# Experts of a mixture layer in 128-token blocks, with the weights as the moving operand from two resident slots

**Trace summary.** How to read it: one execution, slowest core, us unless ns; L and a number is a source line. 1 busy time by engine, 2 the same in 40 slices (tenths; PEclk the granted TensorE clock), 3 DMA queues, 4 the chain that set the end, 5 groups by cost and what they waited for, 6 DMA issues and landing times. The chain is left out here.

```text
span 1984.7 us, 26872 instructions
## 1 busy us (share of the span) xinstructions
PE 1459.2 (74%) x8930; PEld 1331.7 (67%) x8930; DVE 983.9 (50%) x1526; ACT 727.9 (37%) x1336; POOL 657.6 (33%) x525
## 2 busy tenths in 40 slices
PE   1799994056839946755788649689887999999930
PEld 0799994022329935655677549689887999999920
DVE  3850100099982245542555434366644578876413
ACT  1222210077821135442466411344443455455300
POOL 0257777731000012110112100233564445545333
PEclk9999997567559977866787869799988999999965
DMA  4033421031000021110132431455554688886426
GB/s 132 28 110 82 125 79 40 9 128 41 0 0 1 1 67 27 35 30 1 50 88 74 101 88 50 161 214 207 199 180 165 248 274 273 275 280 244 166 84 198
DMA packets 74694, 225.98 MB, mean 114 GB/s; under 512 B 32797, under 2 KB 42135, under 8 KB 62987
## 3 DMA queue, kind: packets, MB, share of 16 engines
q1 hardware_dynamic: 51959, 159.23, 24.7%
q0 software_dynamic: 21376, 62.12, 9.7%
q10 hardware_dynamic: 1300, 3.84, 0.5%
HBM read 176.14 MB, written 48.80 MB: 113 GB/s over the span
## 5 line engine op out<-in xcount | busy, mean ns | idle before, releaser
L1739 POOL TENSOR_TENSOR lo_d<-raw_d,hi_d 128x2304 fp32r<-128x2304 f32 x27 | 158.9, 5886 | 280.0 <-ACT hi_d L1880 280.0
L549 POOL DMA_INDIRECT edges<-set_pair,set_row x160 | 199.4, 1247 | 61.1 <-issue 43.7
L751 PE MATMUL bank<-hot_dst,hot_src 128*125 128x418 bf16 x288 | 108.4, 508 | 125.1 <-DVE hot_dst L645 123.7
L751 PEld LDWEIGHTS bank<-hot_dst,hot_src 128*125 128x125 bf16 x288 | 48.2, 167 | 185.3 <-DVE hot_dst L645 152.0
L98 PE MATMUL bank<-hi_d,unit_h_hi 128*128 128x384 f32 x324 | 120.7, 372 | 46.8 <-DVE y_f L1961 38.7
L98 PE MATMUL bank<-unit_hi,hi_g 128*128 128x256 f32 x486 | 138.7, 285 | 3.0 <-DVE unit_lo L1935 3.0
L99 PE MATMUL bank<-unit_lo,hi_g 128*128 128x256 f32 x486 | 138.3, 285 | 0.0
L100 PE MATMUL bank<-unit_hi,lo_g 128*128 128x256 f32 x486 | 138.3, 285 | 0.0
L98 PE MATMUL bank<-unit_hi,hi_u 128*128 128x256 f32 x486 | 137.6, 283 | 0.0
L99 PE MATMUL bank<-unit_lo,hi_u 128*128 128x256 f32 x486 | 137.6, 283 | 0.0
L100 PE MATMUL bank<-unit_hi,lo_u 128*128 128x256 f32 x486 | 137.6, 283 | 0.0
(11 more groups left out here) (306 smaller groups left out, 4341.4 us busy)
## 6 DMA issues: line engine op xcount, KB each, us to landing
staging<-in_experts SPq DMA_DIRECT2D x27, 1152.0 KB, 9.1
raw_u<-in_experts SPq DMA_DIRECT2D x27, 1152.0 KB, 5.1
raw_d<-in_experts SPq DMA_DIRECT2D x27, 1152.0 KB, 6.8
y<-y_f POOLq DMA_DIRECT2D x54, 384.0 KB, 6.6
raw<-in_w_pieces SPq DMA_DIRECT2D x8, 1152.0 KB, 21.8
hv<-stage SPq DMA_DIRECT2D x4, 1875.0 KB
qk<-stage SPq DMA_DIRECT2D x4, 1875.0 KB
shared_rows<-y POOLq DMA_DIRECT2D x20, 375.0 KB, 10.4
```

The lines of the kernel that those rows point to most:

```text
L549: pool.indirect_dma_start(m["edges"], bass.IndirectOffsetOnAxis(ap=set_row[at][:, u:u + 1], axis=0), set_pair[at][:, u, :], None).then_inc ...
L751: last = pe.matmul(banks[v][0:TP, 0:CH], hot_src[q][:], hot_dst[q][:], start=(u == 0), stop=(u == U - 1))
L1739: pool.tensor_tensor(w_lo["d"][:], raw["d"][:], f32(w_hi["d"][:]), ALU.subtract).then_inc(lo_r["d"], 1)
```

**Starting point.**

- time, three runs: 1987.3, 1986.95, 1985.16 us, median 1986.95
- span of the profiled execution: 1984.7 us (that execution belongs to a separate profiled run; the times beside it are of unprofiled ones)
- busy share: PE 74%, DVE 50%, ACT 37%, POOL 33%
- DMA: 225.98 MB, read 176.14, written 48.80
- first gate product of the experts, last up product: starts at 1278.0, at 1884.4 us
- last products of TensorE: near 1911 us, which makes the expert products 633 us long
- `combine`: from there to the end

**Reference program.**

```python
x = x + _L0_gnn_ref(xn, edge_index, ...) + _L0_mix_ref(xn[None], ...)[0]
x = x + _L0_ffn_ref(_layernorm(x)[None], ...)[0]

# _L0_ffn_ref
scores = softmax(x @ gate_w.T)
_, topk_idx = top_k(scores, 2)
topk_w = take_along_axis(scores, topk_idx, axis=-1)
topk_w = topk_w / (topk_w.sum(axis=-1, keepdims=True) + 1e-08)
# an expert: down(silu(x @ gate.T) * (x @ up.T)), gate and up 384x768, down 768x384
out = sum(shared experts) / 2 + sum over the two chosen of topk_w * expert(x)
```

**Patch.** The expert phase works in blocks: 20 of 125 tokens for the shared experts and 27 (the worst case) of 128 slots for the routed ones. In all three products the tokens are the stationary operand and 384 columns of weights the moving one; the hidden rows are transposed between up and down. The split weights of two experts lie in SBUF, an even and an odd slot; each expert is loaded once and (but for the first) split by GpSimd, high part and rest. TensorE reads from registers which slot and which expert's turn a block has. The normed tokens stay in SBUF (`late`) instead of going to DRAM; the shared blocks are transposed from there and their results added to `x1` straight from PSUM. GpSimd scatters the tokens' whole rows to their sorted places in DRAM (`xs`, zeroed during the projections), and SyncE loads a block's 128 rows plainly. The routing weights are applied in `combine`.

```diff
-UT = 256
-NR = (T * TOPK + NE * (UT - 1)) // UT
-NU = NR + NS * SU
+NR = (T * TOPK + NE * (P - 1)) // P
+NBLK = NS * NT + NR
+WM = KB * HC
...
+            "xs": dram("xs", [NR * P, C]),
...
+            m["late"] = keep("late", [P, NT * C], F32, side="right")
...
             for n in range(2, NPIECE + 2):
+                if n == 4:
+                    sp.wait_ge(zero_set, 1)
+                    sp.dma_start(m["xs"].rearrange("(b p) c -> p b c", p=P),
+                                 zeros[:].unsqueeze(1).broadcast_to([P, NR, C])).then_inc(xs_zeroed, 16)
...
+    def send(self, pool):
+        m = self.m
         pool.wait_ge(self.rows_r, 1)
-        for u in us:
-            pool.indirect_dma_start(self.m["slots"], bass.IndirectOffsetOnAxis(ap=self.s["row"][:, u:u + 1], axis=0),
-                                    self.pair[:, u, :], None).then_inc(self.sent, 16)
-
-    def fetch(self, pool):
-
-        pool.wait_ge(self.sent, 16 * TJ)
-        pool.dma_start(self.m["slot_table"][:, SCOLS:UCOLS, :].rearrange("p c k -> p (c k)"),
-                       self.m["slots"].rearrange("(p c) k -> p (c k)", p=P)).then_inc(self.table_in, 16)
-        pool.wait_ge(self.table_in, 16)
+        for u in range(TJ):
+            i = u // TOPK
+            pool.indirect_dma_start(m["xs"], bass.IndirectOffsetOnAxis(ap=m["slot_of"][:, u:u + 1], axis=0),
+                                    m["late"][0:TP, i * C:(i + 1) * C], None).then_inc(self.sent, 16)
...
+    G, U, TB, HT, DB = banks[0], banks[1], banks[2:4], banks[4], banks[5:7]
+    late, slot_of = m["late"], m["slot_of"]
     with ExitStack() as ctx:
+        w_hi = keep("hi_w", [P, 2 * 3 * WM], F32R, ctx)
+        w_lo = keep("lo_w", [P, 2 * 3 * WM], F32R, ctx)
+        x_hi = [keep(f"block_hi{i}", [P, KB, P], F32R, ctx) for i in range(2)]
+        x_lo = [keep(f"block_lo{i}", [P, KB, P], F32R, ctx) for i in range(2)]
+        act_f = keep("act_f", [P, I], F32, ctx)
+        h_f = keep("h_f", [P, I], F32, ctx)
+        h_hi = keep("block_h_hi", [P, IB, P], F32R, ctx)
+        h_lo = keep("block_h_lo", [P, IB, P], F32R, ctx)
+        raw = [m["staging"][:], late[:, 0:WM], late[:, WM:2 * WM]]
+        x_in = [late[:, 2 * WM + i * C:2 * WM + (i + 1) * C] for i in range(2)]
+        y_f = [late[:, 2 * WM + (2 + i) * C:2 * WM + (3 + i) * C] for i in range(2)]
...
+            for k in (1, 2):
+                sp.wait_ge(w_r[k - 1], 1)
+                sp.dma_start(raw[0], a["experts"][k, NE]).then_inc(staged, 16)
+            for n in range(NSH, NBLK + 2):
+                if n < NBLK:
+                    b = n - NSH
+                    if b == 0:
+                        sp.wait_ge(routing.sent, 16 * TJ)
+                    sp.wait_ge(x_turned, 2 * (NSH if b < 2 else n - 1))
+                    sp.dma_start(x_in[b % 2], m["xs"][b * P:(b + 1) * P, :]).then_inc(x_in_r[b % 2], 16)
+                if n >= NSH + 2:
+                    b = n - 2 - NSH
+                    sp.wait_ge(y_r, 2 * (n - 2) + 2)
+                    sp.dma_start(m["y"][b * P:(b + 1) * P, :], y_f[b % 2]).then_inc(y_stored[b % 2], 16)
+            for v in range(2):
+                sp.wait_ge(y_stored[v], 16 * len(range(v, NR, 2)))
...
+            def split(o, k, at):
+                c = ((o % 2) * 3 + k) * WM
+                pool.tensor_copy(w_hi[:, c:c + WM], raw[at]).then_inc(first_hi[k], 1)
+                pool.wait_ge(first_hi[k], o + 1)
+                pool.tensor_tensor(w_lo[:, c:c + WM], raw[at], f32(w_hi[:, c:c + WM]), ALU.subtract
+                                   ).then_inc(w_r[k], 1)
+                pool.wait_ge(w_r[k], o + 1)
+            loads = [0, 0, 0]
+            def load(o, k, at):
+                loads[at] += 1
+                if o < NS:
+                    pool.dma_start(raw[at], a["experts"][k, NE + o]).then_inc(raw_in[at], 16)
+                else:
+                    e = pool.value_load(m["turn_expert"][0:1, o - NS:o - NS + 1], min_val=0, max_val=NE - 1)
+                    pool.dma_start(raw[at], a["experts"][k, bass.ds(e, 1), :, :].rearrange("a p c -> (a p) c")
+                                   ).then_inc(raw_in[at], 16)
+            def slot_free(o, k):
+                if o < 4:
+                    upto = NT * (o - 1)
+                else:
+                    upto = pool.value_load(m["blocks_upto"][0:1, o - 4:o - 3], min_val=NSH, max_val=NBLK)
+                if k == 2:
+                    wait_alone(pool, d_done, upto * 2, m["passed"])
+                else:
+                    wait_alone(pool, (g_done, u_done)[k], upto, m["passed"])
+            pool.wait_ge(w_r[2], 1)
+            load(1, 0, 0)
+            for k in range(3):
+                pool.wait_ge(raw_in[0], 16 * loads[0])
+                split(1, k, 0)
+                if k < 2:
+                    load(1, k + 1, 0)
+            routing.send(pool)
+            load(2, 0, 0)
+            for k in range(3):
+                pool.wait_ge(raw_in[0], 16 * loads[0])
+                slot_free(2, k)
+                split(2, k, 0)
+                if k < 2:
+                    load(2, k + 1, 0)
+            load(3, 0, 0)
+            pool.wait_ge(routing.sent, 16 * TJ)
+            pool.wait_ge(x_turned, 2 * NSH)
+            load(3, 1, 1)
+            load(3, 2, 2)
+            for o in range(3, NS + NE):
+                for k in range(3):
+                    pool.wait_ge(raw_in[k], 16 * loads[k])
+                    slot_free(o, k)
+                    split(o, k, k)
+                    if o + 1 < NS + NE:
+                        load(o + 1, k, k)
         @block.tensor
         def _(pe):
+            def turn_x(n):
+                r = rows_of(n)
+                if n >= NSH:
+                    pe.wait_ge(x_in_r[(n - NSH) % 2], 16 * ((n - NSH) // 2 + 1))
+                    at = x_in[(n - NSH) % 2]
+                else:
+                    at = late[0:TP, n % NT * C:(n % NT + 1) * C]
+                for h in range(2):
+                    if n:
+                        pe.wait_ge(x_lo_r, 2 * n - 1 + h)
+                    for b in range(3):
+                        k = 3 * h + b
+                        last = pe.transpose(TB[h][:, b * P:b * P + r], at[:, k * P:(k + 1) * P],
+                                            m["ident"][0:r, 0:r])
                     last.then_inc(x_turned, 1)
+            def into(n, k, bank, done, read, at, order):
+                r = rows_of(n)
+                if n:
+                    pe.wait_ge(read, n)
+                pe.wait_ge(w_r[k], order + 1)
+                for b in range(KB):
+                    if k == 0 and b % 3 == 0:
+                        pe.wait_ge(x_lo_r, 2 * n + 1 + b // 3)
+                    c = bass.ds(at + k * WM + b * HC, HC)
+                    last = three_products(pe, bank[0:r, 0:HC], x_hi[n % 2][:, b, 0:r], x_lo[n % 2][:, b, 0:r],
+                                          w_hi[:, c], w_lo[:, c], b, KB)
+                last.then_inc(done, 1)
+            def turn_h(n):
+                r = rows_of(n)
+                pe.wait_ge(h_r, n + 1)
+                if n:
+                    pe.wait_ge(h_lo_r, n)
                 for i in range(IB):
+                    last = pe.transpose(HT[:, i * P:i * P + r], h_f[0:r, i * P:(i + 1) * P], m["ident"][0:r, 0:r])
+                last.then_inc(h_turned, 1)
+            def down(n, at, order):
+                r = rows_of(n)
+                pe.wait_ge(w_r[2], order + 1)
+                pe.wait_ge(h_lo_r, n + 1)
+                for h in range(2):
+                    if n:
+                        pe.wait_ge(y_r, 2 * n - 1 + h)
                     for i in range(IB):
+                        c = bass.ds(at + 2 * WM + i * C + h * HC, HC)
+                        last = three_products(pe, DB[h][0:r, 0:HC], h_hi[:, i, 0:r], h_lo[:, i, 0:r],
+                                              w_hi[:, c], w_lo[:, c], i, IB)
                     last.then_inc(d_done, 1)
+            def weights_of(n):
+                if n < NSH:
+                    return n // NT * 3 * WM, n // NT
+                b = n - NSH
+                if b == 0:
+                    pe.wait_ge(routing.rows_r, 1)
+                at = pe.value_load(m["block_at"][0:1, b:b + 1], min_val=0, max_val=3 * WM)
+                order = pe.value_load(m["block_turn"][0:1, b:b + 1], min_val=0, max_val=NE - 1)
+                return at, order + NS
+            turn_x(0)
+            now, before = weights_of(0), None
+            for n in range(NBLK):
+                into(n, 0, G, g_done, silu_r, *now)
+                if n + 1 < NBLK:
+                    turn_x(n + 1)
+                into(n, 1, U, u_done, h_r, *now)
+                if n == 4:
+                    routing.group_sums(pe)
+                if n:
+                    down(n - 1, *before)
+                turn_h(n)
+                before = now
+                if n + 1 < NBLK:
+                    now = weights_of(n + 1)
```

(260 more changed lines are left out.)

234 lines of the change are left out of this document (63 added, 171 removed).

**Effect.** New time over old: 0.9597, so faster.

| | before | after |
|---|---|---|
| time, median | 1986.06 us (4 runs, 1984.2 to 1987.3) | 1906.7 us (4 runs, 1903.8 to 1908.38) |
| ratio | | 0.9597, 95% interval 0.9583 to 0.9611 |
| span of the profiled execution | 1984.7 us | 1902.2 us |
| DMA | 225.98 MB | 151.60 MB |
| first gate product of the experts | 1278.0 us | 1265.1 us |

A forecast was written before the change was run, and what follows sets the result against it. The prediction took TensorE to bound the kernel where the change acts. Its terms, 1987 - 139 (fewer slots) + 35 (start and routing) + 75 (row waits), gave 1958 us, range 1895 to 2020.

The forecast's parts named there:

- the main term: Expert phase: a slot costs the same, 47 blocks replace 27 x 2 halves, 494 us against 633, 139 us less.
- the start and routing: Expert phase: start, routing arithmetic on VectorE and first expert's weights through one staging buffer give an estimated 35 us back.
- the wait for the rows of the routed blocks: 27 routed blocks: late row loads stop TensorE some 3 us per block, 70 to 85 us in all, 75 summed.
- store and load: SyncE's queue in routed blocks: store of y and next row load need about 7 us from the down product's end.
- what bounds the phase: Expert phase: TensorE is the bound, busy 145.0 of 150 us at clock 1.00 in steady units.
- the steady block: Block of 128 slots: 54 matmuls of 384 columns, 9.3 us, plus nine transposes, 1.2 us: 10.5 us.
- The ways to slower: Routed blocks: TensorE held another 2 us each, lower clock, late GpSimd splits; about 2025 us; slower overall given 0.28.
- Register loads and computed weight addresses: TensorE, routed blocks: two register loads hidden by the row load; in the slower case, with addresses, another 2 us per block.
- GpSimd's splits: Per expert: subtraction 5.9 us, copy estimated 4 us; 30 us against about 40 us of blocks, just off the path.
- The zeroing of the sorted rows: During the projections: claimed to cost them up to 5 us.
- what the clock would take: Routed blocks: gaps lower TensorE's clock, 0.88 where busy 15.8 of 25 us; effect on the total left uncertain.

**Why the prediction was on the right side and too small.**

The direction and the main term, fewer slots at the same pace, were right. The forecast gain of 29 us was too small because three steps of the sum failed, all on the same side: the start and routing, put at 35 us, took 17; the wait for the rows of the routed blocks, put at 75 us, cost 63, since store and load do not add up to 7 us; and the two ends of the phase, put at nothing, gave 21 us.

**The main cause of the gain.** The expert phase works through 47 blocks of 128 slots (6,016) instead of 27 units of 256 (6,912), and a slot costs TensorE the same. In undisturbed blocks it is 10.41 us per 128 slots; a steady unit of the kernel before kept TensorE busy for 20.8 of its 21.3 us, 10.4 per 128 slots. That is 27 x 20.8 - 47 x 10.41 = 562 - 489 = 73 us of work less, just the seven blocks of padding that fall away. In the traces TensorE is busy 575.9 us from the first expert product to the last before and 511.7 after, 64 us less; by these two sums the time at the slower clock went from some 14 to 23 us. Its idle time in the phase, 57.4 us before and 61.2 after, has no share in the gain. With seven empty blocks put back the kernel took 1995.68 us, against 1988.48 us of the kernel before beside it: the whole gain of 79 us was gone. These blocks cost 89 us and not 73, mostly because they wait for their rows too. The rest of the gain are the two ends, below.

**The smaller block needs the other orientation.** Cutting the old kernel's unit to 128 slots alone made it 2174.2 us. Its gate and up products then move 128 columns and start every 0.11 us, where 256 took 0.12 and 384 take 0.17; so 108 of them per 128 slots are 12 us, and the unit takes 16.0. With the tokens stationary and 384 weight columns moving, 36 products do the same work in 6.2 us. By the Trainium skill, TensorE: Matmul & The Clock Gate, "Back-to-back issue gap", the spacing in a stream is set by weight load and matmul together, about 81 ns at 128 columns; the trace agrees that it doesn't follow the columns in proportion, but has 111 ns for these operands.

**Right: what bounds the phase, and the steady block.** The prediction took a block for 54 products every 0.172 us and 1.2 us of transposes, 10.5 us; it is 10.41 in the shared blocks. 494 us for 47 blocks is 489.

**Wrong in size: the wait for the rows of routed blocks.** The prediction saw that SyncE issues a block's rows only behind the store of an earlier y, and that TensorE would stand about 3 us per block, 75 us in the sum. The wait is there, 24 times, but 48.2 us in all; with the slow pace behind it it costs 63 us (26 routed distances take 333.3 us, where 26 times 10.41 are 270.7, and 269.6 were measured when the rows were issued a block earlier; the whole kernel then took 61.4 us less). The failed step is that store and load in one queue need about 7 us. The load is issued 0.4 us behind the store and does not wait for it to land: in quiet blocks it has landed after 3.4 us, no later than where no store went out just ahead of it (3.7 us in the median with the rows a block earlier), and TensorE waits about 1 us. The 6.6 us came from a store of 384 KB that ran beside 266 GB/s of weight loads; the same store took 2.6 us at the quiet end of the old kernel, and takes 2.6 us in the new one, which loads its weights once per expert. Only five of 26 distances are 17 us or more; there the row load went out 0.2 to 1.6 us behind a weight load, took 6.6 to 9.8 us to land, and TensorE waited 4.2 to 7.4 us. So the change itself had thinned out the traffic beside which the old row was read.

**Wrong: the start and the routing at 35 us.** From the first gate product at 1265.1 to the silu of block 0 at 1284.0 pass 18.9 us, where a gate product alone takes 3.1: 16 us for the first expert's splits, which come one by one through a staging buffer, of which 2 come back since the next silu follows after 8.4 us. Between the silus of the shared blocks two distances stand out (12.9 and 11.1 us against 10.4), another 3 us for all of the routing arithmetic. Together 17 us, 18 less than forecast. In the kernel before the routing did cost more: three units took 28.7 to 32.7 us. But there it was not VectorE's arithmetic that held TensorE. VectorE stood for a permission from GpSimd, 5.9, 5.9 and 8.8 us, while GpSimd issued seven, seven and six scatters of 1.2 us, and TensorE behind it stood 6.4, 6.4 and 9.2 us. The first of the three:

```profile
1436.30 1.14 DVE L1961 TENSOR_SCALAR y_f<-bank,slot_table 128x384 f32<-128x384 f32 x2 [5.94 <-POOLq L1745]
...
1436.97 0.69 PE L98 MATMUL bank<-hi_d,unit_h_hi 128*128 128x384 f32 x1 [6.39 <-DVE y_f L1961]
```

In the new kernel GpSimd's 20 scatters (1353.9 to 1382.2 us) lie in no one's way, since shared results go from PSUM into `x1` with nothing to store; the blocks beside them take 10.4 us.

**Left out of the sum: both ends of the phase.** The first gate product starts 12.9 us earlier. Of this 11 us come with the first rows, which need no gather from DRAM (TensorE waited 12.6 us for it) and lie in SBUF; it now waits 5.2 us for the first split instead. The other 1.9 were there already at the router's first product (1196.4 for 1198.3 us). And from the last store of y to the first gather of `combine` pass 3.6 us (1838.6 to 1842.2) instead of 11.7 (1912.2 to 1923.9), 8 us; both stores land in 2.6 us, so that it is not the store, and what else fills the gap before stays open. `combine` itself is unchanged: 60.8 us before, 60.0 after.

So the forecast of the phase, 494 + 35 + 75 = 604 us, was too long by 5 us of blocks, 12 of waits and 18 of start and routing, and too short by 4 for the last block, from whose silu to its last product pass 11.3 us where a steady block has 7.3 left: 31 in all, and 573 us were measured. The two ends were worth another 21. That makes a gain of 29 + 31 + 21 = 81 us, where the two profiled executions differ by 82.5 us and the medians by 79.

**The ways to slower.** Register loads and computed weight addresses do not show: with the rows loaded a block earlier the routed blocks are 10.37 us apart, the shared ones, which have neither, 10.41. GpSimd's splits were never waited for, neither in the changed kernel nor with the faster blocks of the earlier row loads: its copy takes 2.1 us, not the 4 that were estimated, its subtraction 5.1 where 5.9 was read before. The zeroing of the sorted rows (10,368 KB, 54.5 us to land), put at up to 5 us, cost nothing that shows: it runs under the projections, and the graph phase's table load behind them starts at 392.7 us, before at 393.7.

**The clock.** The prediction left open what the clock would take. The routed stretch from 1500 to 1700 us had a granted clock of 0.91, and 1.00 when the rows were loaded a block earlier. The trace shows how: full speed until the gap, then after 7.4 us of standing products 0.32 us apart (1.2 GHz) for about 4 us, then 0.17 again (2.4 GHz). Gaps of about 1 us, as from 1700 on, left it at 1.00. By the Trainium skill, TensorE: Matmul & The Clock Gate, "HAM oscillation", a wait for DMA between groups of products throttles the array and the next group starts slow; the trace agrees for the long waits.

**What to carry to other kernels.**

Where TensorE is busy nearly all the time, count its work before its waits: padded rows times pace, in the orientation that the smaller tile will have, since here a product with 128 moving columns cost nearly as much as one with 256. Take a transfer's landing time from the traffic that will be left after the change, not from a row read beside more traffic; and look in which order a queue's engine issues: a load that stands behind a store waits for what the store waits for, and moving it ahead was worth another 61 us here. A stage's two ends belong in the sum too, they were a quarter of this gain.

**What was not expected of the hardware.**

- Three-product fp32r matmuls with a full 128-column weight load start 0.111 us apart with 128 moving columns, 0.12 with 256 and 0.172 with 384, all at clock 1.00.
- GpSimd's copy of 128x2304 from fp32 to fp32r takes 2.1 us, as long as ScalarE's (2.12), while its two-operand subtraction of the same size takes 5.1 (5.9 in the kernel before; what makes the difference is not shown):

```profile
L1706 POOL CAST hi_w<-late 128x2304 fp32r<-128x2304 f32 x14 | 29.5, 2109 | 32.4 <-PE bank L96 30.3 <-issue 0.9 <-POOL lo_w L1708 0.7
L1708 POOL TENSOR_TENSOR lo_w<-late,hi_w 128x2304 fp32r<-128x2304 f32 x14 | 71.6, 5115 | 1.2
L1848 ACT ACTIVATE hi_w<-staging 128x2304 fp32r<-128x2304 f32 x3 | 6.4, 2124 | 16.0 <-DMA staging<-in_experts 16.0
```
